# Attention on one Trainium2 core: exponentials two query tiles ahead, pieces in even steps and values in odd steps

## The chip, the cores and the metric

The kernel runs on one core of one Trainium2 chip. The metric is device time in microseconds from one execution. The engines are PE (matmul; PEld is its weight load), DVE (vector), ACT (scalar and activation), POOL (GpSimd) and SP (which only issues DMA here). Each works through its own queue in order and waits for semaphores. PE writes PSUM, which has eight banks of 128 x 512 fp32; ACT and DVE read them.

## The reference

Two layers on x of 2 x 1024 x 256: a selective state space scan and a top-1 mixture of experts, and then attention and a mixture of 60 experts with a shared one. The change lies in the attention alone:

```python
qs = (x @ wq_sem).reshape(b, sl, H, DS)          # H = 16, DS = DG = 64, DV = 128, sl = 1024
ksem = (x @ wk_sem).reshape(b, sl, H, DS)
qg = _rope((x @ wq_geo).reshape(b, sl, H, DG))
kg = _rope((x @ wk_geo).reshape(b, sl, H, DG))
v = (x @ wv).reshape(b, sl, H, DV)
scores = g * sem_scores + (1.0 - g) * geo_scores  # g = sigmoid(gate_logit), per head
scores = jnp.where(causal[None, None], scores, NEG_INF)
attn = jax.nn.softmax(scores, axis=-1)
out = jnp.einsum('bhqk,bkhd->bqhd', attn, v).reshape(b, sl, H * DV)
return out @ wo
```

x here is the layer-normalised input, and the result is added to the residual together with that of the experts.

## The kernel before

The attention stage is 32 iterations `it`, one for each head of each batch. They go in groups of four: `hp` is a pair of heads, c = 0, 1 are its two heads in batch 0, and c = 2, 3 the two in batch 1; `hh` = c % 2 is the head of the pair. Values are computed for two heads at once, so `values` runs only where hh is 0. An iteration has eight steps, one for each query tile qt of 128 rows. The scores of tile qt are (qt + 1) x 128 columns wide, as the mask is causal. All orders are written by hand: `att_pe`, `att_act`, `att_dve` and `att_pool` each give one engine's queue, `heads_loop` repeats them, and semaphores tie them together. Products that need fp32 are made as three fp32r matmuls of a rounded and a rest part (`three`, L854).

PE's step qt (L940 to L970) is, in this order: `transposes(it, qt)` of the probabilities, which waits for that tile's exponential (s_exp); `scores(it, qt + 2)` into a pair of banks that tiles of equal parity share; then `output`, the product of transposed probabilities with the values for a pair of tiles, in even steps, and `project_out`, the product of that with wo, in odd ones; then one fill of bank 7, either `values` for two blocks of rows or `piece`, half of the query or the key projection of the next iteration.

Bank 6 holds `output` and `project_out` in turn. After `output` ACT rounds it to `otr` (L1014) and DVE takes the rest `otl` (L1089), and `project_out` needs both. After `project_out` DVE adds it into the residual (`add_out`, L1097). Bank 7 holds pieces and values in turn, in the order of the list at L818. After values DVE copies them (L1085). After a piece ACT copies two quarters of it swapped (`swap`, L1005 and L1006), DVE multiplies it by the cosine (`turned`, L1081), POOL multiplies and adds the swapped part (`rotate`, L1196 and L1199), ACT rounds the sum (`rounded`, L1010) and DVE takes the rest (`rest`, L1075). Step qt of ACT copies the transposed probabilities (`probs`, L985) and then makes the exponential of tile qt + 1 (`exp_tile`, L998), for which DVE has reduced the maximum (`max_tile`, L1069). Pieces stand in steps 2, 3, 5 and 6 and values in steps 0, 1, 4 and 7 (L827, L828).

DVE also splits the weights of the coming heads (`split_qk`, `split_values`, `split_wo`, L1105 to L1127), in c = 2, 3 and 0. POOL scatters a tile of tokens for the experts in each iteration (L1212 to L1222): two indirect DMAs after the last rotation of this iteration, and it waits for their end before it goes on to the rotations of the next.

Of the kernel before, what the change touches and what calls it, by code (L numbers as in the profile page):

```python
# [65 lines left out]
def build(nc, x_in, a_log, d_param, xproj, dtproj, dt_bias, w13_0, w2_0,  # L66
          router1, w13_1, w2_1, shared13, shared2, wqk, wv_pairs, wo_h, gate_logit, rope, out):
    ctx = ExitStack()
    with ctx:  # L69
# [748 lines left out]
        V01, V23, Q0, K0, V45, Q1, K1_, V67 = range(8)  # L818
# [8 lines left out]
        PIECE = {2: 0, 3: 1, 5: 2, 6: 3}  # L827
        VALUE = {0: 0, 1: 1, 4: 2, 7: 3}  # L828
# [31 lines left out]
        def att_pe(pe):  # L860
# [79 lines left out]
            def body(hp, c, last):  # L940
# [3 lines left out]
                for qt in range(8):  # L944
                    transposes(it, qt)
                    if qt < 6:
                        scores(it, qt + 2, hh)
                    elif not last:
                        scores(it, qt + 2, 1 - hh)
                    if qt == 0 and not first(it):  # L950
                        if hh == 1:
                            pe.wait_ge(s_e7, value_fill(pair, 3))
                        output(it - 1, 3, 1 - hh)
                    if qt == 1 and not first(it):
                        project_out(it - 1, 3, 1 - hh)
                    if qt in (2, 4, 6):
                        output(it, qt // 2 - 1, hh)
                    if qt in (3, 5, 7):
                        if qt == 3 and b == 0:
                            pe.wait_ge(s_wos, 2 * hp + hh + 1)  # L960
                        project_out(it, qt // 2 - 1, hh)
                    if qt in VALUE and hh == 0:
                        if qt == 0 and b == 0:
                            pe.wait_ge(s_wvs, hp + 1)
                        values(VALUE[qt], b, value_fill(pair, VALUE[qt]))
                    if qt in PIECE and not last:
                        p = PIECE[qt]
                        if qt == 2 and next_b == 0:
                            pe.wait_ge(s_ws, 2 * hp + c // 3 * 2 + (1 - hh) + 1)
                        piece(p, next_b, 1 - hh, piece_fill(pair, hh, p))  # L970
# [4 lines left out]
        def att_act(act):  # L975
# [48 lines left out]
            exp_tile(0, 0, 0)  # L1024

            def body(hp, c, last):
                it, pair, hh = 4 * hp + c, 2 * hp + c // 2, c % 2
                n0 = 4 * (it + 1)
                for qt in range(8):
                    probs(it, qt)  # L1030
                    if qt < 7 or not last:
                        exp_tile(it, qt + 1, hh)
                    if qt == 0 and not first(it):
                        output(it - 1, 3)
                    if qt in (2, 4, 6):
                        output(it, qt // 2 - 1)
                    if qt in PIECE and not last:
                        p = PIECE[qt]
                        swap(n0 + p, p, piece_fill(pair, hh, p))
                    if qt in (3, 4, 6, 7) and not last:  # L1040
                        p = {3: 0, 4: 1, 6: 2, 7: 3}[qt]
                        rounded(n0 + p, p, 1 - hh)
# [19 lines left out]
        def att_dve(dve):  # L1062
# [80 lines left out]
            max_tile(0, 0, 0)  # L1143

            def body(hp, c, last):
# [4 lines left out]
                for qt in range(8):  # L1150
                    if qt < 7 or not last:
                        max_tile(it, qt + 1, hh)
                    if qt == 0 and not first(it):
                        rest(n0 - 1, 3, hh)
                    if qt in (4, 5, 7) and not last:
                        p = {4: 0, 5: 1, 7: 2}[qt]
                        rest(n0 + p, p, 1 - hh)
                    if qt == 0 and not first(it):
                        output(it - 1, 3)
                    if qt == 1 and not first(it):  # L1160
                        add_out(it - 1, 3, prev_b, 1 - hh)
# [613 lines left out]
```

## Time and profile before

| | us |
|---|---|
| median of three runs | 1953.38 (1943.53 to 1955.09) |
| profiled execution | 1945.12 |
| its span | 1943.5 |
| busy in the span: PE, DVE, ACT, POOL | 1747.6, 1136.6, 1025.3, 803.3 |
| attention, first transposes to last projection | 445.2 to 1499.6 |

Times in the views count from the span's start. A busy matmul engine is not one at its peak, as matmuls are pipelined and their ends are modelled: two matmuls can be shown to overlap. The distance from start to start tells how fast they go. The granted clock is the share of TensorE's full clock that the chip allowed. The rows below follow one group of four iterations: c = 0 begins at 707.50, c = 1 at 741.62, c = 2 at 773.02 and c = 3 at 807.57 us. A count behind an x is of instructions, and the number in square brackets ahead of a releaser is the idle time before an instruction.

### The profile page before, as it was taken

The numbers are of one execution on the slowest core, as the hardware profiler recorded it, in microseconds if no ns is written. First come the engines' busy times: TensorE is split into PE (matmuls) and PEld (weight loads), VectorE is DVE, ScalarE is ACT, GpSimd is POOL, SyncE is SP. The second block draws the span as 40 slices with busy tenths as digits, with TensorE's granted clock in tenths as the row PEclk, the third lists the DMA queues.
The fourth block names the chain that finished last, engine by engine and source line by source line (L and its number), as shares of the span: only waits on it lengthen the run. The fifth ranks groups of instructions, "written<-read, shape, count | busy, mean of one in ns | idle before, by whom it ended". The sixth has DMA issues, their size and how long they took to land. (4 is left out here: it accounts for less than half of the span.)

```text
span 1943.5 us, 34013 instructions
## 1 busy us (share of the span) xinstructions
PE 1747.6 (90%) x9530; PEld 1381.2 (71%) x9530; DVE 1136.6 (58%) x2173; ACT 1025.3 (53%) x2244; POOL 803.3 (41%) x788
## 2 busy tenths in 40 slices
PE   6399989338999999999999999999999999999998
PEld 2255656327878878887888788887887677767777
DVE  4799953685665555655655555556554343333567
ACT  4599923015656566565656565666564344444322
POOL 1489941423344444344444444444432233222354
PEclk9599999558999999999999999999999899999989
DMA  4752349200000000000000000000101999999623
GB/s 139 284 192 98 107 146 274 88 0 17 20 20 7 25 15 8 22 14 24 14 11 19 20 6 24 14 11 21 39 9 53 294 320 314 317 317 311 183 87 95
DMA packets 100409, 193.36 MB, mean 99 GB/s; under 512 B 15460, under 2 KB 59748, under 8 KB 97748
## 3 DMA queue, kind: packets, MB, share of 16 engines
q1 hardware_dynamic: 58836, 108.76, 17.9%
q0 software_dynamic: 17152, 47.67, 7.5%
q10 hardware_dynamic: 24336, 35.98, 5.5%
q8 instruction: 30, 0.49, 0.1%
q14 instruction: 55, 0.45, 0.1%
HBM read 140.84 MB, written 51.51 MB: 99 GB/s over the span
## 5 line engine op out<-in xcount | busy, mean ns | idle before, releaser
L1196 POOL TENSOR_TENSOR sw<-sw,rope_t 64x512 f32<-64x512 f32 x128 | 164.1, 1282 | 594.4 <-ACT sw L1006 594.4
L916 PE MATMUL ps<-pt,v 128*128 128x256 f32 (+1 forms) x1280 | 278.8, 365 | 8.1 <-DVE v L1085 7.0
L998 ACT ACTIVATE pb<-ps,negmax 128x128 f32<-128x128 f32 (+7 forms) x256 | 190.6, 744 | 146.7 <-DVE negmax L1069 146.7
L916 PEld LDWEIGHTS ps<-pt,v 128*128 128x128 f32 x1280 | 234.2, 191 | 37.2 <-issue 7.1
L985 ACT COPY pt<-ps 128x512 f32<-128x512 f32 (+3 forms) x384 | 171.3, 481 | 84.2 <-PE ps L906 70.2
L906 PE MATMUL ps<-ident,pb 128*128 128x128 f32 x1152 | 173.0, 277 | 46.0 <-ACT pb L998 44.7
L550 POOL DMA_DIRECT2D w2r<-in_w x148 | 77.2, 522 | 319.9 <-PE ps L599 274.8
L1199 POOL TENSOR_TENSOR t<-t,sw 64x512 f32<-64x512 f32 x128 | 185.6, 1450 | 32.7 <-POOL sw L1196 16.0
L906 PEld LDWEIGHTS ps<-ident,pb 128*128 128x128 f32 x1152 | 132.4, 141 | 85.5 <-ACT pb L998 33.1
L1069 DVE TENSOR_REDUCE negmax<-ps 128x1 f32<-128x128 f32 (+7 forms) x256 | 191.4, 748 | 0.0
L1081 DVE TENSOR_TENSOR t<-ps,rope_t 128x512 f32<-128x512 f32 x128 | 88.5, 692 | 172.6 <-ACT sw L1006 172.5
L633 DVE SCALAR_TENSOR_TENSOR ga<-th,ps 128x176 f32<-128x176 f32 x148 | 50.0, 338 | 227.9 <-ACT th L614 227.9
L1089 DVE TENSOR_TENSOR otl<-ps,otr 128x256 fp32r<-128x256 f32 x128 | 54.3, 424 | 201.7 <-ACT otr L1014 170.9
L582 PE MATMUL ps<-w13r,xt 128*128 128x352 f32 x496 | 169.2, 464 | 0.0
L1347 POOL TENSOR_TENSOR hc<-state,crow 128x1024 f32<-128x1024 f32 x64 | 151.2, 2374 | 36.9 <-DVE state L1445 30.7
L856 PE MATMUL ps<-qkr 128*128 128x512 f32 (+3 forms) x384 | 151.7, 395 | 10.9 <-DVE slot L459 10.9
L599 PE MATMUL ps<-w2r,ht 88*128 88x256 f32 x592 | 153.9, 383 | 3.9 <-DMA w2r<-in_w 3.9
L1445 DVE TENSOR_TENSOR_SCAN state<-decay,ps 128x1024 f32<-128x1024 f32 x64 | 145.0, 2278 | 10.6 <-PE ps L1656 8.8
L1097 DVE SCALAR_TENSOR_TENSOR xr<-ps,rinv,xr 128x256 f32<-128x256 f32 x256 | 112.1, 480 | 38.9 <-PE ps L858 36.7
L858 PE MATMUL ps<-qkl,qkr 128*128 128x512 f32 (+3 forms) x384 | 133.4, 347 | 0.0
L857 PE MATMUL ps<-qkr,qkl 128*128 128x512 f32 (+3 forms) x384 | 133.2, 347 | 0.0
L856 PE MATMUL ps<-xnr,wr 128*128 128x512 f32 x256 | 109.8, 429 | 16.0 <-DVE t L1081 16.0
(206 smaller groups left out, 4063.6 us busy)
## 6 DMA issues: line engine op xcount, KB each, us to landing
w13r<-in_w SPq DMA_DIRECT2D x124, 352.0 KB, 5.5
w2r<-in_w POOLq DMA_DIRECT2D x148, 176.0 KB, 5.8
result<-yy ACTq DMA_DIRECT2D x148, 128.0 KB, 4.9
crow<-c_rows SPq DMA_DIRECT2D x32, 512.0 KB, 3.5
t<-sorted SPq DMA_DIRECT2D x124, 128.0 KB, 5.3
sorted<-zeros ACTq DMA_DIRECT2D x15, 1024.0 KB, 16.9
hc<-in_w SPq DMA_DIRECT2D x24, 352.0 KB, 5.2
wraw<-in_wqk SPq DMA_DIRECT2D x16, 256.0 KB, 2.6
```

The source lines that it names most:

```text
L582: last = pe.matmul(ps[:, GU_BANK[b % 2], 0:2 * INNER], r.xt[:, b % 2, c * P:(c + 1) * P], r.w13[:, b, c], start=c == 0, stop=c == DC - 1)
L599: last = pe.matmul(ps[:, DN_BANK[b % 2], 0:D], r.ht[:, b % 2, c], r.w2[:, b, c], start=c == 0, stop=c == 1)
L856: pe.matmul(out_ap, a_r, b_r, start=start, stop=False)
L906: last = pe.transpose(ps[:, 4 + ci % 2, (j - j0) * P:(j - j0 + 1) * P], pb[:, qt % 2, j * P:(j + 1) * P], ident[:])
L916: last = pe.matmul(ps[:, 6, c0:2 * P], v[:, j, hd], pt[g % 2][:, j, c0:2 * P], start=j == 0, stop=j == 2 * g + 1)
L985: act.copy(pt[g % 2][:, j0:j1, cols], ps[:, 4 + ci % 2, 0:(j1 - j0) * P].rearrange("p (j q) -> p j q", q=P)).then_inc(s_pl, 1)
L998: act.activation(pb[:, qt % 2, 0:cols], ps[:, bank:bank + 2, :].rearrange("p a n -> p (a n)")[:, 0:cols], ACT.Exp, bias=negmax[:, par, qn: ...
L1069: dve.tensor_reduce(negmax[:, par, qn:qn + 1], ps[:, bank:bank + 2, :].rearrange("p a n -> p (a n)")[:, 0:cols], AX.X, ALU.max, negate=Tru ...
L1196: g.tensor_tensor(sw[64:128, p % 2, :], sw[64:128, p % 2, :], rope_t[64:128, 1, (p // 2) * 512:(p // 2 + 1) * 512], ALU.mult).then_inc(s_t ...
L1199: g.tensor_tensor(t1[64:128, p % 2, :], t1[64:128, p % 2, :], sw[64:128, p % 2, :], ALU.add).then_inc(s_rot, 1)
L1347: g.tensor_tensor(hc[:, q, c], state[:, q, c], crow[:, q], ALU.mult).then_inc(s_hc, 1)
L1445: v.tensor_tensor_scan(state[:, q, c], decay[:, q, c], ps[:, 4 + 2 * c:6 + 2 * c, :].rearrange("p a t -> p (a t)"), 0.0, ALU.mult, ALU.add ...
```

## The change

Bank 7 is filled in the order Q0, V01, K0, V23, Q1, V45, K1, V67. Pieces stand in steps 0, 2, 4 and 6, on PE between `scores` and `output`; values stand in steps 1, 3, 5 and 7, after `project_out`. ACT makes the exponential of tile qt + 2 in step qt, in even steps behind `swap` (in step 6 ahead of it), and DVE reduces the maximum of tile qt + 2 there. Tiles 0 and 1 are made ahead of the loop. `rounded` and `rest` of a piece come one even step after it. On DVE `add_out` stays in odd steps, and the splits of weights move to other steps.

```diff
@@ -815,7 +815,7 @@
 
             return 8 * it + 2 * g + 2
 
-        V01, V23, Q0, K0, V45, Q1, K1_, V67 = range(8)
+        Q0, V01, K0, V23, Q1, V45, K1_, V67 = range(8)
 
         def first_fill(pair, n):
 
@@ -824,8 +824,6 @@
         def second_fill(pair, p):
 
             return 4 + 12 * pair + 8 + p + 1
-        PIECE = {2: 0, 3: 1, 5: 2, 6: 3}
-        VALUE = {0: 0, 1: 1, 4: 2, 7: 3}
 
         def piece_fill(pair, hh, p):
             return second_fill(pair, p) if hh else first_fill(pair, (Q0, K0, Q1, K1_)[p])
@@ -947,27 +945,31 @@
                         scores(it, qt + 2, hh)
                     elif not last:
                         scores(it, qt + 2, 1 - hh)
-                    if qt == 0 and not first(it):
-                        if hh == 1:
-                            pe.wait_ge(s_e7, value_fill(pair, 3))
-                        output(it - 1, 3, 1 - hh)
-                    if qt == 1 and not first(it):
-                        project_out(it - 1, 3, 1 - hh)
-                    if qt in (2, 4, 6):
-                        output(it, qt // 2 - 1, hh)
-                    if qt in (3, 5, 7):
-                        if qt == 3 and b == 0:
-                            pe.wait_ge(s_wos, 2 * hp + hh + 1)
-                        project_out(it, qt // 2 - 1, hh)
-                    if qt in VALUE and hh == 0:
-                        if qt == 0 and b == 0:
-                            pe.wait_ge(s_wvs, hp + 1)
-                        values(VALUE[qt], b, value_fill(pair, VALUE[qt]))
-                    if qt in PIECE and not last:
-                        p = PIECE[qt]
-                        if qt == 2 and next_b == 0:
-                            pe.wait_ge(s_ws, 2 * hp + c // 3 * 2 + (1 - hh) + 1)
-                        piece(p, next_b, 1 - hh, piece_fill(pair, hh, p))
+                    if qt % 2 == 0:
+                        p, g = qt // 2, qt // 2 - 1
+                        if not last:
+                            if p == 0 and next_b == 0:
+                                pe.wait_ge(s_ws, 2 * hp + c // 3 * 2 + (1 - hh) + 1)
+                            piece(p, next_b, 1 - hh, piece_fill(pair, hh, p))
+                        if g >= 0:
+                            output(it, g, hh)
+                        elif not first(it):
+                            if hh == 1:
+                                pe.wait_ge(s_e7, value_fill(pair, 3))
+                            output(it - 1, 3, 1 - hh)
+                    else:
+                        g = qt // 2 - 1
+                        if g >= 0:
+                            if g == 0 and b == 0:
+                                pe.wait_ge(s_wos, 2 * hp + hh + 1)
+                            project_out(it, g, hh)
+                        elif not first(it):
+                            project_out(it - 1, 3, 1 - hh)
+                        if hh == 0:
+                            m = qt // 2
+                            if m == 0 and b == 0:
+                                pe.wait_ge(s_wvs, hp + 1)
+                            values(m, b, value_fill(pair, m))
             heads_loop(pe, body)
             output(ITS - 1, 3, 1)
             project_out(ITS - 1, 3, 1)
@@ -1022,24 +1024,37 @@
             act.activation(R1.weight[:, :, 0:K1], R1.weight[:, :, 0:K1], ACT.Exp).then_inc(s_w1a, 1)
             act.activation(R1.weight[:, :, K1], R1.logit[:, :, E1], ACT.Exp, scale=-1.0).then_inc(s_w1a, 1)
             exp_tile(0, 0, 0)
+            exp_tile(0, 1, 0)
 
             def body(hp, c, last):
                 it, pair, hh = 4 * hp + c, 2 * hp + c // 2, c % 2
                 n0 = 4 * (it + 1)
+
+                def take_output(qt):
+                    if qt > 0:
+                        output(it, qt // 2 - 1)
+                    elif not first(it):
+                        output(it - 1, 3)
                 for qt in range(8):
                     probs(it, qt)
-                    if qt < 7 or not last:
-                        exp_tile(it, qt + 1, hh)
-                    if qt == 0 and not first(it):
-                        output(it - 1, 3)
-                    if qt in (2, 4, 6):
-                        output(it, qt // 2 - 1)
-                    if qt in PIECE and not last:
-                        p = PIECE[qt]
-                        swap(n0 + p, p, piece_fill(pair, hh, p))
-                    if qt in (3, 4, 6, 7) and not last:
-                        p = {3: 0, 4: 1, 6: 2, 7: 3}[qt]
-                        rounded(n0 + p, p, 1 - hh)
+                    if qt % 2 == 0:
+                        p = qt // 2
+                        if qt > 0 and not last:
+                            rounded(n0 + p - 1, p - 1, 1 - hh)
+                        elif qt == 0 and not first(it):
+                            rounded(4 * it + 3, 3, hh)
+                        if qt == 6 and not last:
+                            exp_tile(it, 8, hh)
+                        if not last:
+                            swap(n0 + p, p, piece_fill(pair, hh, p))
+                        if qt == 2:
+                            take_output(qt)
+                        if qt < 6:
+                            exp_tile(it, qt + 2, hh)
+                        if qt != 2:
+                            take_output(qt)
+                    elif qt < 6 or not last:
+                        exp_tile(it, qt + 2, hh)
             heads_loop(act, body)
             output(ITS - 1, 3)
 
@@ -1141,6 +1156,7 @@
             split_qk(1, 1)
             split_wo(1, 1)
             max_tile(0, 0, 0)
+            max_tile(0, 1, 0)
 
             def body(hp, c, last):
                 it, pair = 4 * hp + c, 2 * hp + c // 2
@@ -1148,39 +1164,42 @@
                 prev_b = ((c + 3) % 4) // 2
                 n0 = 4 * (it + 1)
                 for qt in range(8):
-                    if qt < 7 or not last:
-                        max_tile(it, qt + 1, hh)
-                    if qt == 0 and not first(it):
-                        rest(n0 - 1, 3, hh)
-                    if qt in (4, 5, 7) and not last:
-                        p = {4: 0, 5: 1, 7: 2}[qt]
-                        rest(n0 + p, p, 1 - hh)
-                    if qt == 0 and not first(it):
-                        output(it - 1, 3)
-                    if qt == 1 and not first(it):
-                        add_out(it - 1, 3, prev_b, 1 - hh)
-                    if qt in (2, 4, 6):
-                        output(it, qt // 2 - 1)
-                    if qt in (3, 7):
-                        invert(it, qt // 7, hh)
-                    if qt in (3, 5, 7):
-                        add_out(it, qt // 2 - 1, b, hh)
-                    if qt in VALUE and hh == 0:
-                        values(VALUE[qt], value_fill(pair, VALUE[qt]))
-                    if qt in PIECE and not last:
-                        p = PIECE[qt]
-                        turned(n0 + p, p)
-                    if qt == 1 and c == 2 and not last_pair(hp):
+                    if qt < 6 or not last:
+                        max_tile(it, qt + 2, hh)
+                    if qt % 2 == 0:
+                        p = qt // 2
+                        if qt > 0 and not last:
+                            rest(n0 + p - 1, p - 1, 1 - hh)
+                        elif qt == 0 and not first(it):
+                            rest(4 * it + 3, 3, hh)
+                        if not last:
+                            turned(n0 + p, p)
+                        if qt > 0:
+                            output(it, qt // 2 - 1)
+                        elif not first(it):
+                            output(it - 1, 3)
+                    else:
+                        if qt in (3, 7):
+                            invert(it, qt // 7, hh)
+                        if qt > 1:
+                            add_out(it, qt // 2 - 1, b, hh)
+                        elif not first(it):
+                            add_out(it - 1, 3, prev_b, 1 - hh)
+                        if hh == 0:
+                            values(qt // 2, value_fill(pair, qt // 2))
+                    if qt == 3 and c == 2 and not last_pair(hp):
                         dve.wait_ge(s_b7, piece_fill(pair - 1, 1, 3))
                         split_qk(2 * hp + 2, 0)
                     if qt == 1 and c == 3 and not last_pair(hp):
                         dve.wait_ge(s_b7, first_fill(pair, V67))
                         split_qk(2 * hp + 3, 1)
+                    if qt == 3 and c == 3 and not last_pair(hp):
+                        dve.wait_ge(s_b7, first_fill(pair, V67))
                         split_values(hp + 1)
-                    if qt == 4 and c == 3 and not last_pair(hp):
+                    if qt == 5 and c == 3 and not last_pair(hp):
                         dve.wait_ge(s_b6, project_fill(it - 1, 3))
                         split_wo(2 * hp + 2, 0)
-                    if qt == 4 and c == 0 and not first(it):
+                    if qt == 3 and c == 0 and not first(it):
                         dve.wait_ge(s_b6, project_fill(it - 1, 3))
                         split_wo(2 * hp + 1, 1)
             heads_loop(dve, body)
```

## Rows read from the trace of the kernel before

**Rows 1.** Stretches of attention: length, busy PE, PEld, DVE, ACT, POOL, clock, DMA share, GB/s.

```profile
707.50:741.62 34.12, 34.06 (x216) 29.92 (x217) 19.06 (x36) 20.11 (x44) 14.29 (x15) 1.00 0.02 8
741.62:773.02 31.40, 28.99 (x170) 24.18 (x169) 16.77 (x32) 19.89 (x44) 13.63 (x14) 1.00 0.02 9
773.02:807.57 34.55, 34.21 (x217) 29.82 (x218) 20.01 (x38) 19.98 (x44) 14.32 (x15) 1.00 0.08 27
807.57:840.10 32.53, 29.07 (x171) 24.04 (x169) 19.94 (x40) 19.90 (x44) 13.71 (x14) 1.00 0.06 20
445.20:1499.60 1054.40, 1005.81 (x6114) 860.82 (x6114) 600.80 (x1111) 631.91 (x1394) 431.04 (x418) 1.00 0.05 17
```

**Rows 2.** Waits of PE, 470 to 1480 us: waiter, releaser, total us, times, longest.

```profile
PE ps L906 <- ACT pb L998: 37.9, 60, 1.4
```

**Rows 3.** Timeline of PE in c = 0: start, us, engine, line, operation, count, idle before.

```profile
714.84 0.28 PE L856 MATMUL ps<-wvr,xnr 128*128 128x256 f32 x1
...
716.27 0.49 PE L906 MATMUL ps<-ident,pb 128*128 128x128 f32 x3
...
719.75 0.60 PE L906 MATMUL ps<-ident,pb 128*128 128x128 f32 x4
...
723.80 0.76 PE L906 MATMUL ps<-ident,pb 128*128 128x128 f32 x5
```

**Rows 4.** Timeline of PE in c = 3.

```profile
808.90 3.50 PE L916 MATMUL ps<-pt,v 128*128 128x256 f32 x16 [0.46 <-DVE v L1085]
...
814.57 0.54 PE L906 MATMUL ps<-ident,pb 128*128 128x128 f32 x3 [0.27 <-ACT pb L998]
...
819.33 0.66 PE L906 MATMUL ps<-ident,pb 128*128 128x128 f32 x4 [1.05 <-ACT pb L998]
...
840.10 0.32 PE L906 MATMUL ps<-ident,pb 128*128 128x128 f32 x1 [1.37 <-ACT pb L998]
```

**Rows 5.** Timeline of PE in c = 1.

```profile
746.30 0.38 PE L906 MATMUL ps<-ident,pb 128*128 128x128 f32 x2
...
747.38 0.38 PE L856 MATMUL ps<-wor,otr 128*128 128x256 f32 x1
...
748.63 0.54 PE L906 MATMUL ps<-ident,pb 128*128 128x128 f32 x3 [0.27 <-ACT pb L998]
...
750.07 0.87 PE L916 MATMUL ps<-pt,v 128*128 128x256 f32 x4
750.70 0.48 PE L856 MATMUL ps<-xnr,wr 128*128 128x512 f32 x1
...
752.17 0.60 PE L906 MATMUL ps<-ident,pb 128*128 128x128 f32 x4
```

**Rows 6.** Timeline of DVE in c = 3.

```profile
815.14 0.47 DVE L1110 TENSOR_SCALAR wraw<-wraw,gsc 128x128 f32<-128x128 f32 x2
...
817.78 0.68 DVE L1069 TENSOR_REDUCE negmax<-ps 128x1 f32<-128x512 f32 x1
819.57 0.42 DVE L1089 TENSOR_TENSOR otl<-ps,otr 128x256 fp32r<-128x256 f32 x1 [1.11 <-ACT otr L1014]
820.85 0.69 DVE L1081 TENSOR_TENSOR t<-ps,rope_t 128x512 f32<-128x512 f32 x1 [0.85 <-ACT sw L1006]
```

**Rows 7.** Timeline of ACT in c = 3.

```profile
818.50 0.69 ACT L998 ACTIVATE pb<-ps,negmax 128x512 f32<-128x512 f32 x1 [2.86 <-DVE negmax L1069]
...
819.17 0.36 ACT L1014 CAST otr<-ps 128x256 fp32r<-128x256 f32 x1
819.56 0.58 ACT L1005 COPY sw<-ps 32x512 f32<-32x512 f32 x1
```

**Rows 8.** Timeline of POOL in c = 0.

```profile
711.24 0.97 POOL L1220 DMA_INDIRECT sorted<-staged,slot_cols  x1 [0.30 <-issue]
721.29 1.29 POOL L1196 TENSOR_TENSOR sw<-sw,rope_t 64x512 f32<-64x512 f32 x1 [9.08 <-ACT sw L1006]
```

**Rows 9.** Stretch after the scatter in c = 0, columns as in group 1.

```profile
713.50:721.00 7.50, 7.50 (x50) 6.55 (x49) 3.53 (x7) 3.61 (x9) 0.00 (x0) 1.00 0.00 1
```

## The prediction

> **What bounds the kernel now.** I read the stretches by head iteration first, then the waits of the matrix engine, then its timeline step by step, and last the queues of the engines that release it. An iteration is one head of one batch; c is its place in a group of four. In c = 0 and 2 the matmuls of `values` are on the way, in c = 1 and 3 they are not. "Step" is the turn of the loop over qt that begins with `transposes(it, qt)`.
>
> The attention stage takes 1054.4 us of the span, PE is busy 1005.8 us of it, and the granted clock is 1.00 throughout [rows 1]. No other engine is above 632 us, and DMA moves 17 GB/s. So PE sets the time, and what can be won is the time in which PE stands. By the column of idle time that is little: 37.9 us before `transposes` for ACT's exponential (60 times) [rows 2], and 0.46 us once in each pair of iterations before `output` for DVE's copy of values, as at 808.90 [rows 4].
>
> Starts tell more than idle columns. In c = 3 the step from 814.57 to 819.33 takes 4.76 us [rows 4]; the same step in c = 1 takes 3.54 (748.63 to 752.17) [rows 5]. So 1.22 us are lost at a stop whose idle column says 1.05. c = 0 shows no idle inside, yet its step from 719.75 to 723.80 takes 4.05 [rows 3] where its parts, about 1.54 for transposes and scores, 0.80 for `project_out`, 1.39 to 1.47 for a piece, give 3.73 to 3.81 (0.80, 1.44 for one tile less and 1.47 are read in [rows 5]).
>
> A floor for an iteration without values follows from c = 0: 34.12 us [rows 1], less four times 1.43 us of values (714.84 to 716.27) [rows 3], is 28.40. From that come off some 0.65 us of c = 0's own short stops: 0.24 to 0.32 in the step just worked out, the rest an estimate for phases that begin late by under 0.1. I take 27.75, with 28.40 as the other end. Against it c = 1 loses 31.40 − 27.75 = 3.65 us and c = 3 loses 4.78. With values the floor is 27.75 + 5.72 = 33.47, and c = 0 and c = 2 lose 0.65 and 1.08.
>
> What PE waits for is the exponential, and the chain is visible in c = 3: DVE splits weights from 815.14 on, only then reduces the maximum (817.78) [rows 6], ACT's exponential follows at 818.50 [rows 7], PE's transposes at 819.33 [rows 4]. At the end of c = 1 and c = 3 PE waits 1.37 us for the exponential of a single tile (840.10) [rows 4], as no values matmuls stand in that step.
>
> **The change, part by part.** No matmul, copy, exponential or transfer is added or dropped but for one: the exponential of tile 1 and its maximum move ahead of the loop. The rest is order.
>
> *Exponential two tiles ahead.* Today step qt's exponential of tile qt+1 must end before step qt+1. Afterwards step qt does tile qt+2, and PE has a whole further step (at least 3 us) before it needs it. I cost all exponential waits at nothing. Their cover is the next step of PE; the closest case is tile 4, worked out below with 0.5 us to spare. Splitting two weights in two steps takes the 1.22 us case away as well. If that cover were gone the old waits would be back, no more.
>
> *Piece ahead of output in even steps.* Now ACT and DVE clear two banks behind one step: two copies for bank 7 (`swap`, 0.58 each), then the exponential, then `otr`; DVE `turned`, then `otl`. What is queued behind `swap` on ACT is the exponential and `otr`, and `project_out` of the next step waits for `otl`. Until now a piece or values (1.4 us) stood between `output` and that point; this cover goes. I walk it for each odd step.
> Step 1: the prompt turnaround of bank 6 is 747.38 − 746.30 = 1.08 us [rows 5]; PE's cover is transposes 0.13 and scores 0.83, so it waits 0.12, in every iteration.
> Step 3: `output(0)` is only 0.63 us (750.07 to 750.70) [rows 5]. From the end of the piece: about 0.2 to the first copy, 1.18 for two copies (the multiply of DVE began 1.29 after 819.56) [rows 6, 7], then `otr` 0.36 on ACT, beside it `turned` on DVE (0.69), then `otl` 0.42 [rows 6, 7]: 2.45 to 2.55 us. PE has 0.63 + 1.54 = 2.17. It waits 0.31, in every iteration. Tile 4's exponential follows `otr`: with 0.80, an estimate from 0.69 for four tiles' width (818.50) [rows 7], and the signals it ends 2.7 us after the piece; PE wants it at 2.17 + 0.31 + 0.80 = 3.28.
> Step 5: to the end of the copies 1.38, exponential 1.0 (estimate, three tiles wider), `otr` 0.36, `otl` 0.42 and signals: 3.2 to 3.5. Against it `output(1)`, 1.5 (3.50 for 16 matmuls at 808.90 [rows 4], and 0.63 with them), and transposes and scores of two more tiles, 2.0, an estimate from 1.44 and 1.54: no wait, with little left. Step 7: no wait, as `output(2)` is longer and the exponential stands ahead of `swap`.
> The step 3 and step 5 terms lie between nothing (if DVE serves `otl` earlier) and 0.9 us an iteration (if each link is 0.2 us slower); I take 0.43 with step 1, for every link has a row of its own.
>
> *Values in odd steps, after `project_out`.* Bank 7 must be free for the piece of the next step: about 0.95 us after the last values matmul if DVE is prompt. Transposes and scores cover 1.44 in step 2, more in step 4, and by estimate 1.1 in step 6, whose scores are of one tile; only ahead of c = 1 and 3 they are 0.76. Today that place loses 0.57 (808.90, where 807.57 begins the iteration and 0.76 is work) [rows 1, 4], as DVE's adds are late; I take 0.18 and keep 0.57 as the other end.
>
> *Residual adds and splits.* Adds stay in odd steps. Splits go where DVE has no `turned` or `otl` due for over 1.5 us: nothing, and 0.3 in c = 3 alone as the other end.
>
> *Scatter on POOL.* The first rotation of an iteration comes in step 0 instead of step 2, behind the scatter, whose end POOL waits for. The second scatter is issued by 712.21 and POOL then stands idle 9.08 us [rows 8], so its landing is not seen: it costs between nothing and all of what is late. From 713.5 on there is next to no traffic (1 GB/s) [rows 9], 6.0 us after the iteration began. ACT needs the rotated piece in step 2, 9.5 us after the beginning (8.77 to that step in c = 0, and transposes and a copy); its two operations, the second taken to last 1.29 like the first, make 6.8 the last start. I take nothing, the value nearest to the rows of traffic.
>
> Sum: c = 1 and 3 become 27.75 + 0.43 + 0.18 + 0.08 for switches = 28.44; c = 0 and 2 become 33.47 + 0.43 = 33.90. Eight of each: 8 × (31.40 − 28.44) + 8 × (32.53 − 28.44) + 8 × (34.12 + 34.55 − 67.80) = 23.7 + 32.7 + 7.0 = 63.4 us. I take off 5, an estimate, for the first iteration, which has no output behind it, and the last group, which has no splits and at its end no pieces. The profiled execution took 1945.1, so 1887; it lies 8.3 below the median of the three runs (1953.4), so I add half of that: 1891.
>
> *A rule weighed.* The idle rows [rows 2] give 45 us with the values stop, the starts 80 us, for the same stage. The Trainium skill (Perfetto Trace Analysis, Identifying the Most-Contended Engine) says matmul busy share is no good measure of headroom, as matmuls are pipelined, and names the busy share of weight loads instead. By that the trace agrees: 24.18 of 31.40 us in c = 1 where matmuls show 28.99 [rows 1]. By idle time alone the sum would be the first rival's.
>
> **Rivals.** *Only the idle column is to be had.* 37.9 + 7.4 are shown, the values stop stays and the new waits take 32 × 0.43 = 14: 45 − 7 − 14 = 24, so 1921, with the same 4 for the median 1925. For it: PE reads 95% busy. Against it: the steps by starts.
> *Bank 6 is the new wait.* ACT serves in order; at 819.17 `otr` starts right behind an exponential that waited [rows 7]. The Trainium skill (PSUM — Partial Sum Buffer, Engine vs sequencer instructions) calls ACT's and DVE's queues strict first-in first-out, and the trace agrees at 819.17. If `otr` is late by 0.5 us in each of the four odd steps, 32 × 2 = 64 us go back: no change, 1945 to 1953.
> *POOL is late (slower).* If the scatter reports its end over 3.3 us after its traffic, ACT stands in `rounded`, ahead of `swap`, over 2.5 us in each of 31 iterations: 78 us against 58, so slower by over 1%; at 5 us it stands 4.2, and 31 × 4.2 − 58 = 72 us more, 2017 to 2025. Against it: traffic ends at once.
>
> **How the numbers follow.** Forecast 0.66, idle column only 0.18, no change 0.10, POOL late 0.06. A measurement of this kernel can tell about 1% from no change. Faster by over 1% holds the first two: 0.84; within 1% 0.10; slower 0.06. The low end is every stop gone, 1945 − 80 = 1865, of which the 3 us of switches between precisions stay: 1868; the high end takes in the second case and its slack, 1932.
>
> **What would show it.** Right: no wait of transposes for the exponential; c = 1 and c = 3 near 28.4 us and alike; short waits of `project_out` for `otl` in steps 1 and 3; POOL idle ahead of the first rotation. Wrong: iterations above 30 us, ACT idle for POOL's rotation, `otl` waits over 0.5 us in steps 5 or 7, or a granted clock under 1.00 in the stage.

## The result and the profile after

| | before | after |
|---|---|---|
| median, us (10 runs each, on one chip) | 1946.99 | 1893.04 |
| ratio, 95% interval | | 0.9706 [0.9676, 0.9736] |
| profiled execution, us | 1945.12 | 1896.4 |
| its span | 1943.5 | 1894.8 |
| attention, first transposes to last projection | 1054.4 | 998.6 |
| from the end of attention to the end of the span | 443.9 | 453.4 |

The forecast was 1891.0 (1868 to 1932) and faster. First the stretches of one group (c = 0 to 3) and the stage in the changed kernel, columns as in [rows 1]:

```profile
691.56:725.52 33.96, 33.77 (x219) 30.13 (x218) 20.17 (x37) 20.04 (x46) 14.98 (x19) 1.00 0.02 9
725.52:754.03 28.51, 28.25 (x171) 24.44 (x169) 16.22 (x29) 18.79 (x43) 10.81 (x10) 1.00 0.02 9
754.03:787.90 33.87, 33.77 (x219) 30.11 (x218) 20.78 (x39) 20.02 (x46) 15.54 (x19) 1.00 0.08 27
787.90:816.34 28.44, 28.26 (x171) 24.43 (x170) 19.20 (x37) 18.79 (x43) 10.88 (x10) 1.00 0.07 23
442.84:1441.40 998.56, 989.09 (x6114) 869.18 (x6114) 598.49 (x1111) 613.60 (x1394) 406.03 (x418) 1.00 0.05 18
```

The matmuls are as many as before (6114), the clock is 1.00 as before, and the stage is 55.8 us shorter. c = 1 and 3, which took 31.40 and 32.53 us [rows 1], are now alike. The list of PE's waits from 470 to 1430 us answers to [rows 2] and is complete:

```profile
PE ps L854 <- DVE otl L1104: 2.9, 15, 0.2
PE ps L854 <- DVE v L1100: 0.2, 1, 0.2
```

No wait for the exponential is left of 37.9 us. What the list still shows is in the main a small stop of `project_out` for `otl` in step 3. PE's timeline of that place in c = 0, to set beside [rows 3] (its step 3 begins at 703.78, `project_out` at 705.70):

```profile
703.13 0.81 PE L914 MATMUL ps<-pt,v 128*128 128x256 f32 x4
703.78 0.60 PE L904 MATMUL ps<-ident,pb 128*128 128x128 f32 x4
...
705.28 0.23 PE L877 MATMUL ps<-maskb,ident_b 128*128 128x128 bf16 x1
705.70 0.36 PE L854 MATMUL ps<-wor,otr 128*128 128x256 f32 x1 [0.19 <-DVE otl L1104]
```

The idle column says 0.19, the starts say more: scores to `project_out` take 1.56 us there (704.14 to 705.70), of which 1.17 is work, as the same place took 1.17 to 1.18 in the kernel before, where nothing stopped it. The engines that release it, first ACT (it answers to [rows 7]):

```profile
701.20 0.62 ACT L1012 CAST qkr<-t 128x512 fp32r<-128x512 f32 x1
703.33 0.58 ACT L1007 COPY sw<-ps 32x512 f32<-32x512 f32 x1 [1.50 <-PE ps L856]
703.92 0.58 ACT L1008 COPY sw<-ps 32x512 f32<-32x512 f32 x1
704.52 0.37 ACT L1016 CAST otr<-ps 128x256 fp32r<-128x256 f32 x1
704.79 0.80 ACT L1000 ACTIVATE pb<-ps,negmax 128x640 f32<-128x640 f32 x1
```

and DVE (to [rows 6]):

```profile
704.53 0.69 DVE L1096 TENSOR_TENSOR t<-ps,rope_t 128x512 f32<-128x512 f32 x1 [1.23 <-ACT sw L1008]
705.13 0.41 DVE L1104 TENSOR_TENSOR otl<-ps,otr 128x256 fp32r<-128x256 f32 x1
```

The order is the one that the prediction walked: two copies, then `otr`, then the exponential of tile 4; on DVE `otl` stands right behind `turned`. POOL around the scatter of this iteration (to [rows 8]):

```profile
695.08 0.97 POOL L1239 DMA_INDIRECT sorted<-staged,slot_cols  x1 [0.30 <-issue]
697.72 1.28 POOL L1215 TENSOR_TENSOR sw<-sw,rope_t 64x512 f32<-64x512 f32 x1 [1.67 <-DMA sorted<-staged,slot_cols]
699.16 1.29 POOL L1218 TENSOR_TENSOR t<-t,sw 64x512 f32<-64x512 f32 x1 [0.17 <-POOL sw L1215]
```

The scatter's end is now seen: POOL may go on 1.67 us after the issue ended. The rotated piece is ready at 700.45, ACT takes it at 701.20 and then stands another 1.50 us ahead of `swap` for PE.

Behind attention the kernel is unchanged, but that stretch took 9.5 us more. The first 100 us of it, after and then before, have DMA at 97% of its time in both, and fewer bytes moved after:

```profile
1441.40:1541.40 100.00, 91.81 (x416) 64.70 (x415) 35.67 (x106) 36.31 (x104) 29.11 (x51) 0.95 0.97 292
```

```profile
1499.60:1599.60 100.00, 93.92 (x432) 68.28 (x433) 36.55 (x109) 37.84 (x109) 29.76 (x52) 0.95 0.97 304
```

### The profile page after: what moved, and what is told of

Its sections match the earlier page's. It is cut to its first block and busy times, and to the rows that moved or that the text cites. A ratio compares the mean times of both kernels' runs of the same rounds, so it can differ in the third digit from the quotient of the medians.

```text
span 1894.8 us, 33984 instructions
## 1 busy us (share of the span) xinstructions
PE 1734.8 (92%) x9530; PEld 1388.3 (73%) x9530; DVE 1134.5 (60%) x2173; ACT 1007.7 (53%) x2244; POOL 778.5 (41%) x788
## 5 line engine op out<-in xcount | busy, mean ns | idle before, releaser
L914 PE MATMUL ps<-pt,v 128*128 128x256 f32 (+1 forms) x1280 | 270.5, 358 | 1.7 <-DVE xr L1112 1.6
L914 PEld LDWEIGHTS ps<-pt,v 128*128 128x128 f32 x1280 | 242.4, 190 | 39.8 <-DVE xr L1112 2.0
L1218 POOL TENSOR_TENSOR t<-t,sw 64x512 f32<-64x512 f32 x128 | 165.7, 1294 | 32.9 <-POOL sw L1215 16.0
L904 PE MATMUL ps<-ident,pb 128*128 128x128 f32 x1152 | 167.7, 273 | 6.5 <-ACT pb L1000 6.5
L1007 ACT COPY sw<-ps 32x512 f32<-32x512 f32 x128 | 73.9, 578 | 152.7 <-PE ps L856 152.2
L854 PE MATMUL ps<-xnr,wr 128*128 128x512 f32 x256 | 114.4, 447 | 17.4 <-DVE t L1096 16.2
```

Of the source, the lines that this page charges most:

```text
L854: pe.matmul(out_ap, a_r, b_r, start=start, stop=False)
L904: last = pe.transpose(ps[:, 4 + ci % 2, (j - j0) * P:(j - j0 + 1) * P], pb[:, qt % 2, j * P:(j + 1) * P], ident[:])
L914: last = pe.matmul(ps[:, 6, c0:2 * P], v[:, j, hd], pt[g % 2][:, j, c0:2 * P], start=j == 0, stop=j == 2 * g + 1)
L1218: g.tensor_tensor(t1[64:128, p % 2, :], t1[64:128, p % 2, :], sw[64:128, p % 2, :], ALU.add).then_inc(s_rot, 1)
```

## The experiments

Times of the stage and of iterations are read like those above. The diff of the first is against the kernel before, all others are against the kernel after.

**The two parts alone.** The theory was that the whole gain comes from the exponential's lead and that the order of pieces and values only costs a little; the rival was that the lead without the order runs into other stops.

`e1_exp`: the old order, exponential and maximum two tiles ahead.

```diff
             exp_tile(0, 0, 0)
+            exp_tile(0, 1, 0)
...
-                    if qt < 7 or not last:
-                        exp_tile(it, qt + 1, hh)
+                    if qt < 6 or not last:
+                        exp_tile(it, qt + 2, hh)
```

> The kernel before with one part of the change alone: exponential and maximum two tiles ahead; the old order of pieces, values, adds and splits. Theory (the exponential's lead is what brings the gain, and the old order has more cover for bank 6): attention from 1054.4 to about 1002 us, iterations c = 0 to 3 of about 33.6, 28.6, 33.6 and 29.5 us (c = 3 loses 1.0 at project_out in step 3, because otr stands behind an exponential that waits for the split weights on DVE); total about 0.97 of before. Rival (the new order is needed, since otr and swap queue behind the exponential): attention above 1025 us, c = 1 above 29.5.

Measured: 1939.42 us, ratio 0.9943 [0.992, 0.9966]; the stage takes 1041.9 us, c = 0 to 3 take 34.82, 29.20, 35.44 and 31.10. Its waits of PE, 470 to 1470 us:

```profile
PE ps L916 <- DVE xr L1098: 11.5, 15, 0.8
PE ps L856 <- DVE t L1082: 7.1, 14, 0.6
PE ps L906 <- ACT pt L985: 7.1, 15, 0.5
PE ps L916 <- DVE v L1086: 6.9, 16, 0.5
PE ps L856 <- DVE otl L1090: 6.9, 8, 0.9
```

The exponential has left the list and four releasers have come in; the values' copy (v) was in the list before, with 7.0 us. The first is the residual add: `output` of the next pair of tiles wants bank 6, which `add_out` has not yet cleared. c = 0 and 2 got slower than before (34.12 and 34.55 [rows 1]). The theory fell: the lead alone is worth 12.5 us of the stage (1054.4 − 1041.9).

Part of this time is the granted clock's. In two of the eight c = 3 iterations it fell to 0.50 (the column behind POOL), the first time after stops of PE of 0.94 and 0.57 us:

```profile
1076.30:1079.70 3.40, 3.40 (x11) 2.72 (x12) 1.65 (x4) 1.60 (x4) 1.65 (x2) 0.50 0.00 0
```

The same two stops in other c = 3 iterations, as at 813.57 and 815.12, left it at 1.00. Where it fell the iterations took 32.66 and 32.77 us instead of 31.10. Without the 3.2 us the lead would be worth some 15.7, an estimate; the theory falls all the same.

`e2_order`: the new order, exponential one tile ahead; ACT makes it at the head of each step, ahead of `swap`.

```diff
             exp_tile(0, 0, 0)
-            exp_tile(0, 1, 0)
...
                     probs(it, qt)
+                    if qt < 7 or not last:
+                        exp_tile(it, qt + 1, hh)
...
-                    elif qt < 6 or not last:
-                        exp_tile(it, qt + 2, hh)
```

> The changed kernel with the other part alone: pieces, values, adds and splits in their new places, but exponential and maximum one tile ahead as before. Theory: the maximum now stands behind otl on DVE, so transposes in c = 1 and 3 wait for the exponential 0.5 us in step 2, 0.9 in step 4 and 1.1 in step 6, values cover this in c = 0 and 2: c = 1 about 30.9, c = 3 31.5, c = 0 and 2 33.9; attention about 1035 us, total 0.99 of before. Rival (the parts add up and the order only costs its bank 6 waits): attention 1060 us or more, total 1.00 to 1.01. Second rival (the order alone removes the waits): attention near 1000 us.

Measured: 1935.53 us, ratio 0.9935 [0.9911, 0.996]; stage 1044.1, c = 0 to 3 take 33.97, 30.48, 34.23 and 31.68. Its first two waits:

```profile
PE ps L904 <- ACT pb L1000: 18.1, 46, 0.8
PE ps L854 <- DVE otl L1096: 9.7, 22, 1.0
```

The theory held in the main (the iterations lie within 0.5 us of those expected where the clock held), and neither rival did. The order alone is worth 10.3 us; the exponential (18.1) and `otl` (9.7) still stop PE. In three c = 3 iterations the granted clock fell to 0.50 for 3.4 us (33.22 to 33.27 us instead of 31.68); without these 4.7 us the order would be worth some 15.0, an estimate. So 12.5 and 10.3 apart (15.7 and 15.0 without the clock), 55.8 together: each part takes away a chain behind which the other one's chain was hidden.

**Which part of the order.** `e4_behind` keeps the lead, values in odd steps and the adds, but puts the piece back behind `output` on PE, and what belongs to it on ACT and DVE.

```diff
-                            piece(p, next_b, 1 - hh, piece_fill(pair, hh, p))
                         if g >= 0:
+                            if hh == 0:
+                                pe.wait_ge(s_e7, value_fill(pair, g))
                             output(it, g, hh)
...
+                            piece(p, next_b, 1 - hh, piece_fill(pair, hh, p))
```

> The changed kernel with the piece behind output again in even steps, on PE, ACT (exponential, otr, swap) and DVE (otl, turned); one more wait of PE ahead of output for the values of that pair. Theory (what the new order gives is that pieces and values take turns, so that step 7 has no piece to clear; whether the piece stands ahead of output or behind it matters little, since the wait for otl in step 3 goes and a wait of output for the residual add in step 0 of c = 0 and 2, about 0.45 us, comes): c = 1 and 3 about 28.2 us, c = 0 and 2 about 34.2, attention 996 to 1002 us. Rival (the piece ahead of output is the part that is needed): c = 0 and 2 above 35 us, attention above 1015 us, as where the lead was tried alone.

Measured: 1932.6 us (the kernel before took 1940.68 beside it); stage 1036.5. Its waits of PE begin:

```profile
PE ps L914 <- DVE xr L1111: 20.9, 52, 0.6
PE ps L854 <- DVE t L1095: 5.8, 15, 0.4
PE ps L854 <- DVE otl L1103: 3.9, 8, 0.7
```

The rival held: c = 0 and 2 take 35.1 us. With the piece behind `output` only transposes and scores (and values, where there are any) stand between `project_out` and the next `output`, and PE waits 52 times for the residual add between them. With all the rest given, the place of the piece ahead of `output`, together with what moves with it on ACT and DVE, is worth 1036.5 − 998.6 = 37.9 us. The added wait for the values' copy shows 0.6 us of it.

**What the remaining stops are.** `e3_otl`: in step 2 DVE takes `otl` ahead of `turned`.

```diff
-                        if not last:
+                        if not last and qt != 2:
                             turned(n0 + p, p)
...
                             output(it - 1, 3)
+                        if not last and qt == 2:
+                            turned(n0 + p, p)
```

> The changed kernel with DVE taking otl ahead of turned in step 2, nothing else. Theory (the 0.30 to 0.39 us that project_out of step 3 waits are DVE's turned standing ahead of otl): that wait falls to 0.1 or less, every iteration gets 0.25 us shorter, 28.25 and 33.65 us, attention 990 to 991 us, total 8 us under the changed kernel. Rival (otl is bound by ACT's swap ahead of otr, not by turned): iterations within 0.05 of 28.50 and 33.95. Second rival (turned late holds bank 7 for values): only c = 1 and 3 gain.

Measured: 1889.49 us, ratio 0.9695 [0.9664, 0.9726] (changed kernel 0.9706); stage 992.6, against 998.6 of the changed kernel run once more beside it (`a_again`). The medians do not tell it from the changed kernel (the intervals overlap), the stages do. c = 0 and 1 take 33.75 and 28.32, c = 2 and 3 gain as much, and of PE's waits only this is left:

```profile
PE ps L854 <- DVE v L1100: 0.2, 1, 0.2
```

Half of the step 3 stop was the queue of DVE: scores to `project_out` fell from 1.56 to 1.36 in c = 0, 0.20 of 0.39, and the stage gained 6.0 us where 8 were expected. DVE now stands idle until `otr` ends, and then `otl` begins:

```profile
705.67 0.42 DVE L1104 TENSOR_TENSOR otl<-ps,otr 128x256 fp32r<-128x256 f32 x1 [1.63 <-ACT otr L1016]
```

The Trainium skill (PSUM — Partial Sum Buffer, Engine vs sequencer instructions) calls DVE's queue strictly first-in first-out; by that the trace agrees, since `otl` stood behind `turned` at 705.13 in the changed kernel and waits for `otr` alone here. What is left in step 3 is 0.10 in c = 2 and 3 (1.27), and 0.09 more in c = 0 and 1.

> The changed kernel unaltered, a second profile. Theory (the stage is set by PE's own order and repeats; the 9.5 us by which the stretch after attention was longer than before are that stretch's own variation, from transfers): iterations again 28.50 and 33.9 us to 0.05, attention 998 to 999, the stretch after it several us from the 453.4 of the first profile. Rival (the earlier end of attention makes the experts start worse): that stretch again 452 to 455 us.

Measured: 1895.58 us; 33.96, 28.52, 33.88, 28.46; the stretch behind attention took 451.8 us. The iterations repeat. For the stretch behind, 451.8 lies 1.6 from the first profile and just under the rival's range, so this run decides nothing; the other runs do (below, under what is left open).

`e7_wos`: step 3 of c = 0 and 1 held 0.09 us more than step 3 of c = 2 and 3 (1.56 against 1.47). The only difference is a second semaphore wait of PE there, for split weights that are ready long before. It is moved to the head of step 2.

```diff
+                    if qt == 2 and b == 0:
+                        pe.wait_ge(s_wos, 2 * hp + hh + 1)
                     transposes(it, qt)
...
-                            if g == 0 and b == 0:
-                                pe.wait_ge(s_wos, 2 * hp + hh + 1)
```

> The changed kernel with PE's wait for the split output weights moved from ahead of project_out in step 3 to the head of step 2, in c = 0 and 1; the order of work is the same. Theory (step 3's scores and wait take 1.56 us in c = 0 and 1 and 1.47 in c = 2 and 3 because a second wait stands there, though it is long fulfilled): step 3 falls by 0.09 us to 1.47 in c = 0 and 1, step 2 does not grow; c = 0 33.86, c = 1 28.41. Rival (the 0.09 us are weights arriving late or DVE's other work in batch 0): no change, 1.56.

Measured: 1898.63 us; step 3 of c = 0 and 1 takes 1.47 from scores to `project_out`, as in c = 2 and 3, and these iterations 33.89 and 28.45; the stage 997.9. A wait that holds nothing back cost 0.09 us there. The iterations gained 0.06, as `project_out` itself took 0.02 to 0.03 longer (0.81 to 0.82 for 0.79). The Trainium skill (Perfetto Trace Analysis, Identifying Dependency Chains) says that an instruction which waits for several engines may get extra instructions for waits ahead of it; by that the trace agrees as far as there is such an instruction, though both waits here are for work of DVE. At the line where `project_out` waits for `otl` it stands on PE's queue 16 times in the changed kernel, once in each c = 0 and 1:

```profile
L919 PEldq EVENT_SEMAPHORE  x16: 51/51/51, 455.9 to 1362.4; - x16
```

`e7_wos` has none there.

**POOL's slack, the slower rival.** `e5_pool1` puts one spare multiply (about 1.3 us) ahead of the scatter, `e6_pool3` three.

```diff
+                for j in range(3):      # range(1) in e5_pool1
+                    if not (isinstance(it, int) and it == 0 and j == 0):
+                        g.wait_ge(s_spare, 3 * it + j)
+                    g.tensor_tensor(spare[:], rope_t[0:64, 1, 0:512], rope_t[0:64, 0, 0:512], ALU.mult).then_inc(s_spare, 1)
```

> The changed kernel with one spare multiply of 64x512 (about 1.3 to 1.4 us) on POOL ahead of each scatter. Theory (ACT takes the first rotated piece 0.75 us after it is ready in c = 0 and 2 and then stands 1.5 us ahead of swap, so 2.2 us are free, and over 3 in c = 1 and 3): iterations within 0.1 us of 28.50 and 33.9, attention 998 to 1001 us. Rival (POOL is already the bound behind the scatter): every us of POOL comes back, c = 0 and 2 about 35 us, attention about 1020 us.

Measured: 1902.48 us, iterations 33.96, 28.51, 33.89, 28.44 and the stage 998.6, as without it; the time is longer by the stretch behind attention (455.8).

> The same with three spare multiplies, about 4.1 us. Theory: c = 0 and 2 lose 4.1 less 2.2, 1.9 us at project_out in step 3, 35.8 us; c = 1 and 3 up to 0.5 us; attention 1025 to 1038 us, the slower outcome that a late scatter would have had. Rival (POOL has far more room): as the changed kernel, 998 to 1001 us. Second rival (no room): 4.1 us in each iteration, 1125 us.

Measured: 1945.42 us, stage 1038.5. c = 0 of the second group takes 37.12, c = 2 takes 35.57. ACT now stands in `rounded` for POOL and PE behind it; both rows are from that c = 0, the second is its `project_out` of step 3:

```profile
590.51 0.62 ACT L1014 CAST qkr<-t 128x512 fp32r<-128x512 f32 x1 [3.01 <-POOL t L1220]
```

```profile
593.52 0.36 PE L856 MATMUL ps<-wor,otr 128*128 128x256 f32 x1 [1.82 <-DVE otl L1106]
```

The iterations are near those of the theory, the stage is just above its range. With one spare multiply the lateness is free. With three the first rotation of c = 2 begins 10.04 us after its iteration, 6.39 in the changed kernel: 3.65 us late, of which 1.68 come back (35.57 for 33.89). So the slack is about 2.0 us, near the 0.75 + 1.50 of the rows shown for c = 0. The extra 1.5 us of c = 0 have another cause, and it is in the granted clock (the column behind POOL) right after the stop:

```profile
589.60:594.60 5.00, 3.18 (x24) 2.87 (x23) 2.75 (x6) 3.74 (x8) 2.92 (x3) 1.00 0.00 0
594.60:597.60 3.00, 3.00 (x17) 3.00 (x16) 1.51 (x4) 0.67 (x2) 0.51 (x1) 0.50 0.00 0
597.60:600.60 3.00, 3.00 (x16) 2.45 (x15) 1.87 (x4) 1.27 (x3) 0.00 (x0) 0.94 0.00 0
```

**A version that goes on from there.** `e8_values`: the edits of `e3_otl` (in c = 1 and 3 only) and `e7_wos`, and in odd steps values ahead of `project_out` on PE, their copy ahead of `add_out` (not of `otl`, as the expectation words it) on DVE, so that values cover the turn around `otl` as a piece covers that of the add. `a_rep` is the changed kernel beside it.

```diff
+                        if hh == 0:
+                            m = qt // 2
+                            if m == 0 and b == 0:
+                                pe.wait_ge(s_wvs, hp + 1)
+                            values(m, b, value_fill(pair, m))
                         if g >= 0:
                             project_out(it, g, hh)
```

> The changed kernel with three edits: in odd steps the value piece goes ahead of project_out on TensorE and its copy ahead of otl on VectorE; in step 2 otl goes ahead of turned; TensorE's one wait for wo is put at the head of step 2. Theory (what is left in the odd steps is the turn around otl, and a value piece covers it as a query/key piece covers the residual add): the waits of project_out in steps 1 and 3 (.12 and .30 us) go, c=1 and 3 take about 28.0 us, c=0 and 2 about 33.4, attention about 983 us, ratio to the kernel before about .962. Rival (bank 7 is not free that early, or the residual add comes later by the copy and the output of the next step waits instead): no gain over the kernel with otl first alone, attention about 992 us, ratio .969, and a wait for the residual add or for the copy of the values in the list of TensorE's waits.

> The changed kernel as it is, on the same chip as the kernel with the value piece first, for a direct comparison. Both theories: iterations of 33.95, 28.50, 33.88 and 28.45 us as before, attention 998.6 us, ratio .97 as measured; the stretch behind attention between 444 and 456 us.

Measured: 1883.03 us, ratio 0.9658 [0.9627, 0.9689], and 1895.2 us, 0.9714 [0.9686, 0.9742], for the changed kernel. The stages are 984.0 and 998.2 us. The stretches of one group:

```profile
691.87:725.34 33.47, 33.47 (x219) 29.98 (x217) 19.88 (x35) 20.03 (x46) 14.99 (x19) 1.00 0.02 9
725.34:753.30 27.96, 27.96 (x171) 24.37 (x169) 16.48 (x32) 18.78 (x43) 10.79 (x10) 1.00 0.02 10
753.30:786.77 33.47, 33.47 (x218) 29.99 (x217) 20.42 (x37) 20.02 (x46) 15.55 (x19) 1.00 0.08 27
786.77:814.73 27.96, 27.96 (x170) 24.37 (x169) 19.47 (x40) 18.78 (x43) 10.87 (x10) 1.00 0.07 24
```

The theory held for the size (28.0, 33.4 and 983 expected; the ratio 0.962 lies just under the interval), and not for every place. In c = 0 and 2 the stops of steps 1 and 3 are gone, as it said: scores last 0.83 and 1.18 there, 0.95 and 1.56 in c = 0 of `a_rep`. In c = 1 and 3 the 0.12 of step 1 stays; what went is the wait for the values at their head (0.92 to 0.65 from scores to the piece), as the copy comes earlier, and 0.20 to 0.29 in step 3.

## Why the prediction was right, and where it was not

Behind a measured value, what was forecast stands in brackets.

*Exponential waits at nothing*: right, none is in the list. That tile 4's exponential behind `otr` would be in time held too.

*The walk through the odd steps*: nearly exact. Step 1: scores 0.95 us where 0.83 is work, a wait of 0.12 (0.12). Step 3: 0.30 in c = 2 and 3, 0.39 in c = 0 and 1 (0.31); the 0.09 between them is the second semaphore wait (`e7_wos`), which the prediction did not have. Steps 5 and 7: none. Values ahead of a piece: 0.27 (0.18). The iterations came out at 28.51 and 28.44 (28.44), 33.96 and 33.87 (33.90). That c = 3 fits to the hundredth is luck: its stops are 0.69 us (0.61), and what is left, 27.75, is less than the floor with the 0.08 "for switches" (27.83), a term that no row of the prediction shows.

*The floor from c = 0*: it was read off one iteration with an estimate of 0.65 us of short stops. `e8_values` shows that it can be reached, not that nothing goes below it: c = 0 and 2 run at 33.47, the floor given (33.47), and c = 1 at 27.96, of which step 1 shows 0.12 and step 3 about 0.10 as a wait: 27.74 (27.75).

*POOL at nothing*: right. The last start given was 6.8 us after the iteration's; in c = 0 POOL's first rotation begins at 6.16 in the group shown and at about 6.56 in most others, which leaves 0.75 and 0.35 us ahead of `rounded`. The rival of a late POOL is real: in `e6_pool3` some 3.6 us of lateness gave 39.9 of the 55.8 us back, falls of the clock included. Its price was too high: it charged all the time that ACT stands in `rounded` to each of 31 iterations. ACT stood there 3.0 to 3.2 us in c = 0 and 2, and these lost 1.7 to 1.8 where the clock held, as ACT had stood 1.50 ahead of `swap` anyway; c = 1 and 3 lost 0.3 and 0.6.

*The sum*: a regular group gave 132.60 − 124.78 = 7.82 us, eight of them 62.6 (63.4). The ends of the stage gave back 6.8 (5 estimated): 4.6 in the last group, which had less to lose before (128.98 us, now 125.76), and 2.0 in the first (129.73, now 123.95), whose first iteration grew from 31.97 to 33.04 us. So 55.8, where 58 was forecast; the medians differ by 54.0. From the profiled execution's own time the forecast was 1887, and it took 1896.4: 2.2 of the difference lie in the stage, 9.5 in the stretch behind attention, against 2.4 gained ahead of it. That the median came within 2.0 us of 1891.0 is in part luck: 4 us were added because the profiled execution lay 8.3 below the median of three runs, and it lies only 1.9 below that of ten.

*The step that failed* is the account of what each part brings. The prediction let the exponential's lead bring nearly the whole gain and entered "Piece ahead of output in even steps" as a loss of cover alone, 0.43 us an iteration. Of the order it saw only the turn that loses its cover, that around `otl`. It did not see that the even order gives a cover to turns that have none in the old one: there c = 1 and 3 have no fill of bank 7 in steps 0, 1, 4 and 7, and once the exponential is early, the residual add ahead of the next `output`, the copies of probabilities behind `swap` and `rounded`, and bank 7 end last instead (`e1_exp`). In the kernel before these stood behind the exponential's stop and, but for the values' copy, are in no row. The floor was a floor of the work, read off without asking which order can reach it: by the same working the lead alone would have been forecast near 1000 us of stage, and it takes 1041.9.

*The rivals*: "only the idle column" gave the stage 24 us, and 55.8 came: more than all idle time listed before. The starts were the right reading. "Bank 6 is the new wait" came to 2.9 us in the changed kernel's list. In `e2_order` `otl` is late by up to 1.0 us (22 waits), and where the piece does not stand ahead of `output`, bank 6 stops PE by DVE's add (15 waits in `e1_exp`, 52 in `e4_behind`).

*Left open*: splits in their new steps were priced at nothing, and in the changed kernel c = 2 and 3 are no longer than c = 0 and 1. Whether moving them brought anything by itself was not tried, but `e1_exp`, which has them in the old steps, shows that they matter. There DVE splits two weights in step 1 of c = 3, and ACT's exponential, with `otr` behind it, waits for the maximum:

```profile
811.06 0.82 DVE L1070 TENSOR_REDUCE negmax<-ps 128x1 f32<-128x640 f32 x1
```

```profile
811.91 0.80 ACT L998 ACTIVATE pb<-ps,negmax 128x640 f32<-128x640 f32 x1 [3.30 <-DVE negmax L1070]
```

c = 2 takes 0.62 us more than c = 0 there, and c = 3 1.90 more than c = 1, nearly all of it in step 3: some 20 of the 43.3 us between this stage and that of the changed kernel. That the splits cause it is read from these rows and was not tried. In `e4_behind`, with the splits in the new steps, c = 3 still takes 1.5 more than c = 1, so the new steps alone do not take this away.

The stretch behind attention took 443.7 to 455.8 us over the kernels of this study, none of which changes it: 453.4, 451.8 and 451.6 in the three profiles of the changed kernel, 443.7 in those of `e2_order` and `e8_values`. It does not follow the end of attention: `e8_values`, where attention ends earliest, has 443.7, and `e1_exp`, where it ends 44 us after that of the changed kernel, 455.8. DMA is busy 97% of the first 100 us there; what sets its pace from run to run was not found, and differences below some 12 us in one execution say nothing about attention.

## What to carry to other kernels

Read how far starts lie apart, not only the idle column, and take a floor from the iteration that hides its stops best; it told the time of an iteration within 0.1 us. When two chains of releasers end close to each other, the parts of a change are no sum (12.5 and 10.3 us apart, 55.8 together): for each wait taken away, ask which chain ends next, and walk that one too. A bank used in turn by two products needs other work of PE between them at both turns, and a filler that is moved uncovers one turn and covers the other: price both.

## What was not expected of the hardware

A semaphore wait that was fulfilled long before cost 0.09 us ahead of a matmul that also waited for something else (1.56 against 1.47 in step 3), 0.06 of it in the whole iteration. In `e6_pool3` the granted clock fell to 0.50, the lower level of 1.2 GHz, for about 3.4 us after PE had stood 1.82 us; in other iterations of the same run it stayed at 1.00 after stops of as much as 2.04 us, and in `e1_exp` it fell after stops of 0.94 and 0.57 us in one c = 3 and not in another, so the length of a stop alone does not tell. Where it fell in `e6_pool3`, an iteration took 1.3 to 1.6 us more (37.12 to 37.32 against 35.76 to 35.81 in c = 0), nearly as much as the stop itself. In the kernel after, with no stop over 0.2 us in the list, it is 1.00 in all rows shown of the stage.
